# One K projection load and matmul group per 512 tokens, half of them moved between LayerNorm tiles

**Profiler page.** How to read it: one execution, slowest core, us unless ns; L and a number is a source line. 1 busy time by engine, 2 the same in 40 slices (tenths; PEclk the granted TensorE clock), 3 DMA queues, 4 the chain that set the end, 5 groups by cost and what they waited for, 6 DMA issues and landing times.

```text
span 3176.1 us, 40967 instructions; the slowest of 8 cores (3153.7 to 3176.1 us)
## 1 busy us (share of the span) xinstructions
PE 2455.0 (77%) x14265; PEld 1332.8 (42%) x14265; DVE 630.4 (20%) x1673; ACT 933.4 (29%) x1639; POOL 590.8 (19%) x1071
## 2 busy tenths in 40 slices
PE   3577746788754599967999878886449997899986
PEld 1223222222211377733777422221117875278752
DVE  3332343111125500020000011112470002010010
ACT  1100010699950122210222039997002222022210
POOL 1100010000000033323333320000003332333333
PEclk8698867888865699989999998888559998999999
DMA  4222114000000199979999990000009997999999
GB/s 115 67 47 40 34 67 106 29 4 4 3 3 1 67 357 353 358 261 367 350 350 360 349 327 4 4 4 4 0 1 319 361 354 252 397 336 359 353 338 349
DMA packets 161916, 591.77 MB, mean 186 GB/s; under 512 B 20920, under 2 KB 23096, under 8 KB 157368
## 3 DMA queue, kind: packets, MB, share of 16 engines
q0 software_dynamic: 151344, 552.14, 51.1%
q1 hardware_dynamic: 10376, 37.01, 3.6%
HBM read 325.23 MB, written 8.39 MB: 105 GB/s over the span
## 4 chain that ended last, share of the span: by engine, by line
PE 56%; DVE 13%; DMA 12%; ACT 10%; issue 8%; DVEq 1%; SPq 0%; POOL 0%; ACTq 0%; POOLq 0%
PE pAB L696 13%; PE pAB L687 13%; ACT arena L464 9%; DMA warena<-wd 8%; PE pCD L290 5%; PE pAB L290 5%; PE pCD L658 3%; PE pE L476 3%; PE pAB L444 3%; PE pF L476 2%; PE pAB L561 2%; DVE stat L193 2%; PE pT L232 2%; DMA warena<-wu 2%; DMA warena<-wg 2%
## 5 line engine op out<-in xcount | busy, mean ns | idle before, releaser
L696 PE MATMUL pAB<-ln_fm,warena 128*128 128x256 bf16 x4096 | 492.0, 274 | 12.6 <-DMA warena<-wu 11.4
L687 PE MATMUL pAB<-ln_fm,warena 128*128 128x256 bf16 x4096 | 491.9, 274 | 11.5 <-DMA warena<-wg 7.7
L677 POOL DMA_DIRECT2D warena<-wg x256 | 136.3, 532 | 1736.1 <-PE pAB L687 1036.7
L687 PEld LDWEIGHTS pAB<-ln_fm,warena 128*128 128x128 bf16 x4096 | 397.8, 98 | 123.3 <-issue 39.8
L696 PEld LDWEIGHTS pAB<-ln_fm,warena 128*128 128x128 bf16 x4096 | 400.4, 98 | 65.5 <-issue 17.8
L464 ACT ACTIVATE arena<-pAB,bias_s 128x512 bf16<-128x512 f32 x512 | 374.0, 730 | 47.1 <-PE pCD L451 44.1
L464 ACT ACTIVATE arena<-pCD,bias_s 128x512 bf16<-128x512 f32 x512 | 376.4, 735 | 0.0
L444 PE MATMUL pAB<-q_fm,k_fm 64*128 64x512 bf16 x512 | 217.7, 435 | 134.7 <-ACT arena L464 129.6
L703 ACT ACTIVATE gtmp<-pAB,sg_s 128x256 bf16<-128x256 f32 x256 | 121.4, 474 | 563.4 <-PE pAB L696 510.1
L711 DVE TENSOR_TENSOR arena<-gtmp,utmp 128x256 bf16<-128x256 bf16 x256 | 75.1, 293 | 1062.4 <-ACT utmp L707 1062.4
L232 PE MATMUL pT<-eyeb_s,lnstage 128*128 128x128 bf16 x384 | 77.8, 259 | 198.7 <-DVE arena L235 95.7
(11 more groups left out here) (117 smaller groups left out, 2071.3 us busy)
## 6 DMA issues: line engine op xcount, KB each, us to landing
warena<-wd POOLq DMA_DIRECT2D x512, 512.0 KB, 6.0
warena<-wg POOLq DMA_DIRECT2D x256, 512.0 KB, 3.8
warena<-wu POOLq DMA_DIRECT2D x256, 512.0 KB, 4.8
xstage<-x SPq DMA_DIRECT2D x16, 1024.0 KB, 5.9
warena<-wqt POOLq DMA_DIRECT2D x16, 512.0 KB, 6.2
x<-x SPq DMA_DIRECT2D x8, 1024.0 KB, 14.7
y<-x SPq DMA_DIRECT2D x8, 1024.0 KB, 5.4
warena<-wkt POOLq DMA_DIRECT2D x8, 512.0 KB, 6.2
```

The source lines that it names most:

```text
L687: ttg = P.do("t", lambda e, it=it, wb=wb, c=c: e.matmul(pA[0:128, 0:256], wgb[wb][:, c, :], ln2_fm[:, c, 0:256], start=(c == 0), stop=(c = ...
L696: ttu = P.do("t", lambda e, it=it, wb=wb, c=c: e.matmul(pB[0:128, 0:256], wub[wb][:, c, :], ln2_fm[:, c, 0:256], start=(c == 0), stop=(c = ...
```

**Timings so far.**

| | us |
|---|---|
| time, median of 3 (lowest, highest) | 3177.41 (3172.7, 3178.81) |
| the profiled execution's own time | 3178.01 |
| its span on the slowest core (core 3; fastest 3153.7) | 3176.1 |
| busy in the span: TensorE, ScalarE, VectorE, GpSimd | 2455.0, 933.4, 630.4, 590.8 |
| K of H = 0, in the trace | from 343 to 399 |
| LayerNorm and V of H = 1 | from 399 to 528 |
| K of H = 1 | from 528 to 580 |
| granted TensorE clock, 346 to 390 | 0.73 |
| granted TensorE clock, 391 to 470, and 471 to 516 | 0.65, 0.62 |

**Task.**

```python
def attn(x):                      # x: layernormed
    q, k, v = x @ Wq.T, x @ Wk.T, x @ Wv.T        # 2048, 512 and 512 columns
    # 4 groups of 8 query heads over 8 key/value heads, head size 64
    probs = softmax(q k^T / 8)
    a_dot = probs @ v
    a_mem = elu(q) @ memory / (elu(q) @ memory_norm)
    w = sigmoid(memory_weight)
    return a_dot * (1 - w) + a_mem * w

def ffn(x):                       # w_*: int8, 2048 x 8192 and 8192 x 2048
    gate = silu((x @ w_gate) * s_gate)
    up = (x @ w_up) * s_up
    return ((gate * up) @ w_down) * s_down

x = x + attn(layernorm(x))
x = x + ffn(layernorm(x))
```

**Change tried.** A new function `emit_k_chunk` loads the block of K weights j2 and computes one group of 512 tokens with it, so that each block is now loaded once for each of the two token groups. In H = 1 the first token group (tokens 1024 to 1535) of blocks 0, 1 and 2 is recorded behind the tails of tiles 12, 13 and 14, ahead of the statistics of the tile after next, and that of block 3 behind the tail of the last tile. The second token groups stay where the K stage is. In H = 0 both groups stay in the K stage, each with a load of its own into the same buffer. The norms are computed where they were, and wait for both copies.

```diff
--- before.py
+++ after.py
@@ -265,11 +265,13 @@
 
         def norm_k_chunk(j2, H, t_evac):
             tok = t_evac
+            if (j2, H, 0) in t_k_evac:
+                tok = [tok, t_k_evac[(j2, H, 0)]]
             for hl in range(2):
                 tvq = P.do("v", lambda e, j2=j2, H=H, hl=hl: e.tensor_tensor(
                     sqs[:, 0:512], k_fm[:, j2, H * 1024 + hl * 512: H * 1024 + (hl + 1) * 512],
                     k_fm[:, j2, H * 1024 + hl * 512: H * 1024 + (hl + 1) * 512], ALU.mult),
-                    waits=[tok], inc=True)
+                    waits=(tok if isinstance(tok, list) else [tok]), inc=True)
                 tt = P.do("t", lambda e: e.matmul(
                     pF[0:2, 0:512], blk2[:], sqs[:, 0:512], start=True, stop=True),
                     waits=[tvq], inc=True)
@@ -316,6 +318,22 @@
                     bank[:, 0:512].rearrange("p (h d) -> p h d", d=64)),
                 16, [t_wv, t_tile[i], t_vones])
 
+        def emit_k_chunk(j2, H, tcH):
+            wb = j2 % 2
+            t_wk = P.do("g", lambda e, j2=j2, wb=wb: e.dma_start(
+                out=wgb[wb][:], in_=wkt_d[j2].rearrange("p (c m) -> p c m", m=128)),
+                waits=[war_wbuf[wb]], stream="wg%d" % wb)
+            tv = qkv_group(
+                lambda c, wb=wb: wgb[wb][:, c, :],
+                lambda c, tcH=tcH: A_ln[:, c, tcH * 512:(tcH + 1) * 512],
+                lambda e, bank, j2=j2, H=H, tcH=tcH: e.tensor_copy(
+                    k_fm[:, j2, H * 1024 + tcH * 512: H * 1024 + (tcH + 1) * 512],
+                    bank[:, 0:512]),
+                16, [t_wk, t_tile[H * 8 + tcH * 4 + 3]])
+            t_k_evac[(j2, H, tcH)] = tv
+            war_wbuf[wb] = ("t", P.cnt["t"])
+            return tv
+
         t_apply = [None] * 16
         for H in range(2):
             for i8 in range(8):
@@ -327,9 +345,13 @@
                 tv3 = emit_ln_stats(xstage[:, sl, :], sl, [t_x[i]], war_lnst[sl])
                 if i8 > 0:
                     emit_tile_tail(i - 1)
+                    if H == 1 and i8 >= 5:
+                        emit_k_chunk(i8 - 5, 1, 0)
                 t_apply[i] = emit_ln_apply(xstage[:, sl, :], sl, tv3, eng="g")
                 war_xstage[sl] = t_apply[i]
             emit_tile_tail(H * 8 + 7)
+            if H == 1:
+                emit_k_chunk(3, 1, 0)
             t_half[H] = t_tile[H * 8 + 7]
 
             if H == 0:
@@ -349,21 +371,11 @@
                     war_wbuf[wb] = ("t", P.cnt["t"])
                     norm_q_chunk(j)
             for j2 in range(4):
-                wb = j2 % 2
-                t_wk = P.do("g", lambda e, j2=j2, wb=wb: e.dma_start(
-                    out=wgb[wb][:], in_=wkt_d[j2].rearrange("p (c m) -> p c m", m=128)),
-                    waits=[war_wbuf[wb]], stream="wg%d" % wb)
                 for tcH in range(2):
-                    tv = qkv_group(
-                        lambda c, wb=wb: wgb[wb][:, c, :],
-                        lambda c, tcH=tcH: A_ln[:, c, tcH * 512:(tcH + 1) * 512],
-                        lambda e, bank, j2=j2, H=H, tcH=tcH: e.tensor_copy(
-                            k_fm[:, j2, H * 1024 + tcH * 512: H * 1024 + (tcH + 1) * 512],
-                            bank[:, 0:512]),
-                        16, [t_wk, t_tile[H * 8 + tcH * 4 + 3]])
-                t_k_evac[(j2, H)] = tv
-                war_wbuf[wb] = ("t", P.cnt["t"])
-                norm_k_chunk(j2, H, tv)
+                    if H == 1 and tcH == 0:
+                        continue
+                    emit_k_chunk(j2, H, tcH)
+                norm_k_chunk(j2, H, t_k_evac[(j2, H, 1)])
             if H == 0:
                 t_k0_done = ("t", P.cnt["t"])
             t_qkv_done[H] = ("t", P.cnt["t"])
```

**Estimate beforehand.** The prediction took a serial chain of TensorE with VectorE as the bound around the change; 28 + 4 + 2 = +34 us on 3177 gave 3210 us, 8 times in 10 between 3198 and 3224.

**After the run.** The kernel now needs 0.94% more time.

The changed kernel takes 3209.9 us (median) against 3178.3 us before, measured beside it: 1.0094 times the time of before, with a 95% interval of 1.0076 to 1.0111. By the ratio it is slower by 30 us. Three of the ten executions before and two of the ten of the changed kernel came out 3 to 7% slower, some of their cores at a lower granted clock; they are in the two medians but not in the ratio, which is why the medians lie 31.6 us apart.

A forecast was written before the change was run, and what follows sets the result against it.

The forecast's parts named there:

- A load that waits for the group just computed: K stage, H = 0: each reload issues only after the first group, 6.7 to 7 us four times, +28 us.
- The clock falls in the gaps: K stage, H = 0: gaps may pull granted clock 0.73 toward 0.65; eight groups, up to 1 us more each, +4 us.
- The moved groups neither gain nor lose: H = 1: four groups leaving the K stage save 19 us, between LayerNorm tiles they cost 21 to 23; about +2 us.
- The loads of H = 1 stay hidden: K loads in H = 1: they alternate buffers and have about 9 us to land in, so they stay hidden.

**Why the prediction was right.**

The main cause of the 30 us is the reload in H = 0, the first half of the tokens, into the buffer that TensorE has just read: on the slowest core TensorE waits 26.5 us for it, and the matmuls of the stage run 8.6 us longer because the clock falls. Put into the old kernel alone, the reload makes 1.0093 times the old time, where the whole change makes 1.0094.

**A load that waits for the group just computed: right.** The prediction said that the second group of a K block would wait 6.7 to 7 us for its own weights, four times, +28 us. On the slowest core TensorE idled 5.9, 7.5, 7.4 and 5.7 us, 26.5 us in all, and on a quicker core 23.2 us (four waits of 5.7 to 5.9). The forecast was 1.5 us too high: it took 6.2 us to landing, the median of the old kernel's K loads, and the four reloads of this core landed in 5.3, 6.8, 6.8 and 5.0 us. It is the wait on the buffer and not the traffic: with the same sixteen loads, but the second load of a block sent to the other buffer, the time was 0.9983 times the old one (0.9955 to 1.0010). The Trainium skill, on its page "DMA: Bandwidth & Descriptors", section "Rules for kernel authors", advises to issue a DMA early and wait for it late. These two runs agree: loads that can be issued a group earlier make 0.9983 times the old time, and loads that can't make 1.0094, some 35 us more.

**The clock falls in the gaps: right in kind, too small.** The prediction gave +4 us, from up to 1 us more a group. The eight groups of the stage took 47.2 us on the slowest core against 38.6 before, +8.6 us (4.76, 6.25, 6.16, 6.19, 6.13, 6.20, 6.13 and 5.36 us, against four pairs of 9.78, 9.65, 9.58 and 9.55), and +5.4 us on a quicker one (44.0). This term was mis-sized because the pair of K groups that uses one block of weights, 32 matmuls in 9.6 us, was taken for two halves of 4.8. It isn't two equal halves: on the slowest core of the old kernel the copies of the two results start 3.45 us apart, so the first half takes 6.1 to 6.3 us, at a granted clock of 0.57 (mostly 1.2 GHz), and the second some 3.5 us, at 1.00 (2.4 GHz). A wait between them takes the fast half away: the four second groups now take 24.0 us where they took 13.8, and the first ones 23.2 where they took 24.8. With 24 matmuls of no use put into each wait, the group behind the load took 3.6 us in 28 of 32 cases, and three blocks took 54.1 us instead of 61.4, although TensorE had more to do. The Trainium skill describes such a case on its page "TensorE: Matmul & The Clock Gate", section "HAM oscillation — how this bites in real kernels": in a kernel measured there, each burst of matmuls behind a wait for DMA starts with the slow clock. The trace agrees, with 6.2 us for 16 matmuls behind the wait and 3.6 behind the fill.

**The moved groups neither gain nor lose: right in the balance, both sides too large.** The prediction had 19 us leaving the K stage of H = 1 and 21 to 23 us coming back between the LayerNorm tiles. Moving them alone gave 1.0008 times the old time (0.9991 to 1.0025), and the stretch of both stages went from 180.9 us to 179.5 to 180.9. But a moved group costs some 3.4 us and not 5.5: it follows the V group directly and runs in 3.6 us, at the high clock. From the statistics of tile 8 to those of tile 15, with two moved groups between them, the slowest cores took 101.2 us before (399.40 to 500.64) and 108.1 us in the changed kernel (435.60 to 543.67). And taking a group out of a pair saves 3.5 us and not 4.8, since what is taken away is the fast half (a pair of 9.52 us becomes a single group of 6.04 to 6.07). So some 14 us left the K stage and some 14 came back, where 19 and 21 to 23 were forecast; both prices were too high, by about as much, and that cancelled. The reason it named for the missing gain held: VectorE, which takes its instructions in order, can't start the next statistics before it has copied K, and so has to wait for the whole K group. With the copy of K recorded behind the next statistics, the two tile intervals fell by 6.5 us together on the core looked at, and the stretch to 168.8 to 170.6 us on seven of eight cores. On that core another 5 us of this came from a higher clock in the K stage, the reason for which is open.

**The loads of H = 1 stay hidden: right.** No K load stands in the chain behind the K stage of H = 0 of the changed kernel's slowest core.

**The sum.** On the slowest cores +35.0 us and -0.8 us, against 32 and +2 forecast. The errors partly cancel: the wait 1.5 us too high, the clock 4.6 us too low, H = 1 2.8 us too high. That 3210 us was forecast and 3209.9 measured is luck to that degree. The slow clock and two long landings met on the slowest core; on the seven others three K blocks of H = 0 take 60.1 to 62.5 us and not 69.2. Since the time is that of the slowest core, it holds part of this: between the two profiled executions the slowest core's span grew by 32.7 us, and that of the median core by 24.0 us (3172.8 to 3196.8).

**What to carry to other kernels.**

When a computation is split so that each part loads its own operand, look at which buffer the second load goes to: into the one just read it costs a whole landing for every part, here 5.7 to 7.5 us of waiting each, and into another one nothing that could be measured. A wait put between two groups of matmuls can cost more than its length: here it also took away the fast half of the pair; read a pair's halves apart before you price one of them. Work moved into another engine's idle time only fills it if no in-order engine has to wait for its result there: record the copy of the result behind what the next step needs first.

**What the runs showed of the hardware.**

The same 16 matmuls of 128 x 512 took anything from 3.47 to 6.5 us, by the clock that the execution had in that place (3.6 us at a granted clock of 1.00, 6.2 us at 0.57). Where it stands is not fixed by the kernel: in one execution of the old kernel, three K blocks took 36.2 us on two cores, 41.0 on one and 41.2 on five. In one execution of the changed kernel the LayerNorm and K stages of H = 1 came out 5 to 6 us shorter on three of the eight cores, where the last two groups took 3.57 us each and not 6.0 to 6.1.

The landing of a 1 MB reload (f32 in memory, 512 KB as bf16 on chip) in the changed kernel took 5.0 to 5.4 us in 23 of 32 cases (four on each core), and 6.0 to 7.6 us in the other nine. What made the difference was not looked into.
